# Three of sixteen scan states get their input product from ScalarE and TensorE instead of VectorE

## The edit

For states 6, 8 and 14 the product of du and B is no longer made by `drive`. TensorE turns du so that tokens lie on the partitions (`turn_du`, in slots 0 and 1) and turns B likewise (`turn_b`, slot 2); ScalarE keeps both in SBUF (`keep_duT`, `keep_bt`) and scales the rows of turned du by a column of turned B, four instructions of 128 x 256 a state (`scale_b`, slots 3, 4 and 5); TensorE turns each product back into pD by eight transposes (`turn_back`), after the scan of the step before. `spread_b` and `drive` run for the 13 other states. Besides, the statistics of the batch after next move on VectorE from slot 9 to slot 5, the normalized skip rows on ScalarE from slot 7 to slot 6 behind the first copy of the residual projection, one correction matmul of B from slot 9 to slot 10, and the last of the four scatters of a batch on GpSimd goes one step later. Some waits are adapted. The diff, without the adapted waits of other stages:

```diff
 
+        turned_in = (6, 8, 14)
+        others = [n for n in range(NS) if n not in turned_in]
+        ORD, TRN = len(others), len(turned_in)
+        bt = sb("bt", [P, JT, NS])
+        ms = sb("ms", [P, 2, JT, DI])
+        duT = az[:].rearrange("p (j c) -> p j c", j=JT)
+        ms_of = [ms[:, 0], zt[:].rearrange("p (j c) -> p j c", j=JT), ms[:, 1]]
+
+        def ordinal(b, n):
+            return b * ORD + others.index(n)
+
         pY = ctx.enter_context(nc.psum_tensor("pY", [P, HALF * L], F32))
         pB = [bank("pB0"), bank("pB1")]
 
...
                     act.wait_ge(S["delta_ready"], b)
+                    act.wait_ge(S["tm_ps"], (b - 1) * TRN + 2)
                 act.wait_ge(S["dt_ps"], 2 * b + h + 1)
                 nc.scalar.activation(zt[:, h * L:(h + 1) * L], pP[:], ACT.Identity,
...
                                      ).then_inc(S["ln_ready"], 1)
+
+            def keep_bt(b):
+                act.wait_ge(S["bt_ps"], b + 1)
+                nc.scalar.activation(bt[:], pQ[:, 0:JT * NS].rearrange("p (j n) -> p j n", j=JT),
+                                     ACT.Copy).then_inc(S["bt_ready"], 1)
+
+            def keep_duT(b, half):
+                if half == 0:
+                    act.wait_ge(S["delta_ready"], b + 1)
+                act.wait_ge(S["dut_ps"], 2 * b + half + 1)
+                nc.scalar.activation(duT[:, 2 * half:2 * half + 2],
+                                     pQ[:].rearrange("p (j c) -> p j c", j=2), ACT.Copy
+                                     ).then_inc(S["dut_ready"], 1)
+
+            def scale_b(b, i):
+
+                if i == 0:
+                    act.wait_ge(S["bt_ready"], b + 1)
+                    act.wait_ge(S["dut_ready"], 2 * b + 2)
+                    if not early(b, 1):
+                        act.wait_ge(S["tm_ps"], b * TRN)
+                for j in range(JT):
+                    last = nc.scalar.activation(
+                        ms_of[i][:, j], duT[:, j], ACT.Identity,
+                        scale=bt[:, j, turned_in[i]:turned_in[i] + 1])
+                last.then_inc(S["ms_ready"], 1)
 
             def decay(b, p, n):
                 g = b * NS + n
...
                 elif slot == 6:
-                    pre_res(b, p, 0)
                     pre_res(b, p, 1)
                 elif slot == 7:
                     pre_silu(b, p)
...
                     ahead = following(b, p, n, AHEAD)
                     if ahead:
                         decay(*ahead)
+                    if n in (1, 2):
+                        keep_duT(b, n - 1)
+                    elif n == 3:
+                        keep_bt(b)
+                        scale_b(b, 0)
+                    elif n == 4:
+                        scale_b(b, 1)
+                    elif n == 5:
+                        scale_b(b, 2)
                     if not early(b, 1):
                         post(b - 1, 1 - p, n)
-                    if n == 7:
+                    if not late(b, 1):
+                        if n == 6:
+                            pre_res(b + 1, 1 - p, 0)
+                            skip(b, p)
+                        pre(b + 1, 1 - p, n)
+                    elif n == 6:
                         skip(b, p)
-                    if not late(b, 1):
-                        pre(b + 1, 1 - p, n)
                     if not late(b, 2):
                         norm(b + 2, p, n)
 
...
                         pre_du(b + 1, 1 - p)
                     if not early(b, 2):
                         k, j = n // JT, n % JT
-                        if j == 0:
-                            scatter(b - 2, p, k, 0)
-                            scatter(b - 2, p, k, 1)
-                        elif j < JT - 1:
-                            scatter(b - 2, p, k, j + 1)
+                        lead = k < TOPK - 1
+                        for i in range(JT):
+                            if j == (max(i - 1, 0) if lead else min(i + 1, JT - 1)):
+                                scatter(b - 2, p, k, i)
 
             nc.gpsimd.memset(hT[:, 0:TAPS - 1], 0.0).then_inc(S["w_pool"], 1)
             nc.gpsimd.memset(dA[:, :, L:L + 1], 0.0).then_inc(S["w_pool"], 1)
...
             def pre_stats(b, p):
                 dve.wait_ge(S["xa_in"], b * 16 + 16)
-                if not early(b, 2):
-                    dve.wait_ge(S["skip_ready"], b - 1)
                 stats(xa, st, S["pre"], b * PRE)
                 aggregate(mv[:, b % 4], st, S["var_ready"])
 
...
                     dve.wait_ge(S["du_ready"], b + 1)
-                dve.wait_ge(S["b_ps"], g + 1)
+                i = ordinal(b, n)
+                dve.wait_ge(S["b_ps"], i + 1)
                 if not early(g, 1):
                     dve.wait_ge(S["h_done"], g)
                 nc.vector.tensor_tensor(
                     pD[:].rearrange("p (h l) -> p h l", h=HALF), du[:, p],
-                    pB[n % 2][:].rearrange("p (o l) -> p o l", o=1).to_broadcast([P, HALF, L]),
+                    pB[i % 2][:].rearrange("p (o l) -> p o l", o=1).to_broadcast([P, HALF, L]),
                     ALU.mult).then_inc(S["dbu_ready"], 1)
 
             def scan(b, n):
                 g = b * NS + n
-                dve.wait_ge(S["dbu_ready"], g + 1)
+                if n in turned_in:
+                    dve.wait_ge(S["tm_ps"], b * TRN + turned_in.index(n) + 1)
+                else:
+                    dve.wait_ge(S["dbu_ready"], ordinal(b, n) + 1)
                 dve.wait_ge(S["da_ready"], g + 1)
                 if not early(g, RING):
                     dve.wait_ge(S["hc_ready"], g - RING + 1)
...
                         post_hot(b - 1)
                     elif n == 15:
                         post_sum(b - 1, 1 - p)
-                if n == 9 and not late(b, 2):
+                if n == 5 and not late(b, 2):
                     pre_stats(b + 2, p)
 
             def heavy(b, p, n):
                     scan(b, n)
                     light(b, p, n)
                     after = following(b, p, n, 1)
-                    if after:
+                    if after and after[2] not in turned_in:
                         drive(*after)
                     heavy(b, p, n)
 
...
                    ).then_inc(done, 1)
 
             def spread_b(b, p, n):
-                g = b * NS + n
+                i = ordinal(b, n)
                 if n == 0:
                     pe.wait_ge(S["s_ready"], b + 1)
-                if not early(g, 2):
-                    pe.wait_ge(S["dbu_ready"], g - 1)
-                mm(pB[n % 2][:], sel[:, n, :], bcs[:, p], start=True, stop=True
+                if not early(i, 2):
+                    pe.wait_ge(S["dbu_ready"], i - 1)
+                mm(pB[i % 2][:], sel[:, n, :], bcs[:, p], start=True, stop=True
                    ).then_inc(S["b_ps"], 1)
+
+            def turn_b(b):
+                pe.wait_ge(S["dut_ready"], 2 * b + 2)
+                for j in range(JT):
+                    last = nc.tensor.transpose(pQ[:, j * NS:(j + 1) * NS],
+                                               bcf[0:NS, j * P:(j + 1) * P], ident[0:NS, 0:NS])
+                last.then_inc(S["bt_ps"], 1)
+
+            def turn_du(b, p, half):
+                if half == 0:
+                    pe.wait_ge(S["du_ready"], b + 1)
+                    if not early(b, 2):
+                        pe.wait_ge(S["rk_done"], b - 1)
+                else:
+                    pe.wait_ge(S["dut_ready"], 2 * b + 1)
+                for i in range(2):
+                    j = 2 * half + i
+                    for h in range(HALF):
+                        last = nc.tensor.transpose(pQ[:, i * DI + h * P:i * DI + (h + 1) * P],
+                                                   du[:, p, h, j * P:(j + 1) * P], ident[:])
+                last.then_inc(S["dut_ps"], 1)
+
+            def turn_back(b, n):
+
+                i = turned_in.index(n)
+                pe.wait_ge(S["ms_ready"], b * TRN + i + 1)
+                pe.wait_ge(S["h_done"], b * NS + n)
+                for h in range(HALF):
+                    for j in range(JT):
+                        last = nc.tensor.transpose(
+                            pD[:, h * L + j * P:h * L + (j + 1) * P],
+                            ms_of[i][:, j, h * P:(h + 1) * P], ident[:])
+                last.then_inc(S["tm_ps"], 1)
 
             def gather_state(b, n, h):
                 g = b * NS + n
...
                 elif pre and slot == 9:
                     pre_bc(b + 1, 1 - p)
                 elif pre and slot == 10:
+                    pre_less(b + 1, 1 - p, 0, S["hi_ready"], S["mid_ps"])
                     pre_dt(b + 1, 1 - p, 0)
                 elif post and slot == 11:
                     post_xnT(b - 1)
                     pre_res(b + 1, 1 - p, 1)
                 elif pre and slot == 8:
                     pre_dr(b + 1, 1 - p)
-                elif pre and slot == 9:
-                    pre_less(b + 1, 1 - p, 0, S["hi_ready"], S["mid_ps"])
                 elif pre and slot == 10:
```

(24 more changed lines are left out.)

## The program it belongs to

```python
def _selective_scan(u, delta, A, B, C, D):
    deltaA = jnp.exp(jnp.einsum('bld,dn->bldn', delta, A))
    deltaBu = jnp.einsum('bld,bln,bld->bldn', delta, B, u)
    def step(h, inp):
        dA, dBu, Ct = inp
        h = dA * h + dBu
        y = jnp.einsum('bdn,bn->bd', h, Ct)
        return (h, y)
    ...
    return y + u * D
```

## Baseline

| what | value |
|---|---|
| time, median of 3 runs | 1705.47 us (1705.09 to 1708.14) |
| the profiled execution: its time, its span | 1705.5 us, 1703.7 us |
| busy in the span: PE, DVE, ACT, POOL | 1422.9, 1412.5, 1083.5, 1264.6 us |
| mean granted TensorE clock | 0.952 of full speed |

### One profiled run, no edit

The page is one execution under the profiler, slowest core; times in us unless marked ns, Lnnn a source line. Parts: engine busy times, 40 slices in busy tenths (PEclk is TensorE's granted clock), DMA queues, the critical chain, the costliest instruction groups (busy, mean ns, idle before and its releaser), DMA issues. The chain is left out here.

```text
span 1703.7 us, 27193 instructions
## 1 busy us (share of the span) xinstructions
PE 1422.9 (84%) x7023; PEld 825.4 (48%) x7023; DVE 1412.5 (83%) x2037; ACT 1083.5 (64%) x2195; POOL 1264.6 (74%) x1105
## 2 busy tenths in 40 slices
PE   3588889888888898888888888774399999999966
PEld 1233334333333343333333433332399989999932
DVE  3699999999999999999999989894277777777735
ACT  2765865866757667667576676655266666666635
POOL 3166688888888888888888878897477766667753
PEclk9699999999999999999999999987699999999989
DMA  6121222232323222323232223222444444444356
GB/s 75 58 75 59 91 90 102 86 119 78 111 84 108 92 102 86 116 80 111 82 105 98 100 86 104 81 79 94 126 128 126 132 126 130 129 129 125 108 229 265
DMA packets 120666, 183.33 MB, mean 108 GB/s; under 512 B 47603, under 2 KB 97407, under 8 KB 110278
## 3 DMA queue, kind: packets, MB, share of 16 engines
q1 hardware_dynamic: 95622, 133.56, 24.9%
q0 software_dynamic: 21440, 42.26, 7.3%
q10 hardware_dynamic: 3456, 5.79, 1.0%
HBM read 127.01 MB, written 56.47 MB: 108 GB/s over the span
## 5 line engine op out<-in xcount | busy, mean ns | idle before, releaser
L760 POOL TENSOR_TENSOR hc<-hs_wd,cs_bd 128x1024 f32<-128x1024 f32 x256 | 604.2, 2360 | 109.0 <-DVE hs_wd L941 67.6
L941 DVE TENSOR_TENSOR_SCAN hs_wd<-dA,pD 128x1024 f32<-128x1024 f32 x256 | 585.0, 2285 | 7.8
L1258 PE MATMUL pY<-hc,ident 128*128 128x512 f32 x1024 | 504.8, 611 | 2.8 <-POOL hc L760 2.0
L1505 POOL DMA_INDIRECT expert_out<-yo,xr x286 | 284.7, 995 | 132.2 <-issue 97.4
L930 DVE TENSOR_TENSOR pD<-du,pB 128x1024 f32<-128x1024 f32 x256 | 313.9, 1226 | 34.6 <-PE pB L1249 10.6
L1258 PEld LDWEIGHTS pY<-hc,ident 128*128 128x128 f32 x1024 | 197.4, 197 | 193.7 <-issue 175.8
L570 ACT ACTIVATE dA<-delta,a_neg 128x512 f32<-128x512 f32 x256 | 182.6, 713 | 136.8 <-DVE hs_wd L941 82.0
L822 POOL DMA_INDIRECT expert_rows<-rows,slu x224 | 226.7, 1012 | 51.5 <-issue 47.6
L1567 DVE TENSOR_SCALAR ut<-pU,bu 128x256 f32<-128x256 f32 x286 | 125.4, 479 | 121.0 <-PE pU L1635 120.7
L573 ACT ACTIVATE dA<-delta,a_neg 128x511 f32<-128x511 f32 x256 | 181.0, 707 | 0.0
L1651 PE MATMUL pO<-hs_wd,it 128*128 x1144 | 174.1, 288 | 0.0
(11 more groups left out here) (218 smaller groups left out, 2016.2 us busy)
## 6 DMA issues: line engine op xcount, KB each, us to landing
cs_bd<-c_rows SPq DMA_DIRECT2D x64, 1024.0 KB, 4.7
xr<-expert_rows SPq DMA_DIRECT2D x143, 194.0 KB, 2.5
yk<-expert_out SPq DMA_DIRECT2D x16, 1024.0 KB, 7.1
expert_out<-yo,xr POOLq DMA_INDIRECT x286
xa<-in_L_attn_x_dram SPq DMA_DIRECT2D x16, 256.0 KB, 2.9
xb<-in_L_attn_x_dram SPq DMA_DIRECT2D x16, 256.0 KB, 3.2
x_mid<-x1s SPq DMA_DIRECT2D x16, 256.0 KB, 2.5
xm<-x_mid SPq DMA_DIRECT2D x16, 256.0 KB
```

The source lines that it names most:

```text
L760: nc.gpsimd.tensor_tensor(hc[:, n % RING].rearrange("p (h l) -> p h l", h=HALF), hs[:, n % RING].rearrange("p (h l) -> p h l", h=HALF), cs ...
L941: nc.vector.tensor_tensor_scan(hs[:, n % RING], dA[:, n % RING], pD[:], 0.0, ALU.mult, ALU.add).then_inc(S["h_done"], 1)
L1258: last = mm(pY[:, h * L:(h + 1) * L], ident[:], hc[:, n % RING, h * L:(h + 1) * L], start=(n == 0), stop=(n == NS - 1))
L1505: nc.gpsimd.indirect_dma_start(yk_d, bass.IndirectOffsetOnAxis(ap=ids[:, u, sx, ID:ID + 1], axis=0), yo[:, u % 4, sx, :], None, bounds_che ...
```

## On the chip

Run time stayed within half a per cent, down by 0.4%.

The changed kernel takes 1701.70 us (median of 18 runs, 1696.73 to 1705.93) against 1708.41 us for the kernel before (18 runs, 1704.03 to 1714.54): 0.996 of the time, 95% interval 0.9949 to 0.997. It is faster, by 6.7 us; 37 us had been forecast, and the time lies above the stated range (1645 to 1694 us).

What follows compares the result with a forecast made beforehand. VectorE was taken to bound the sixteen scan batches of about 67.9 us; gains of 1.2, 0.9 and 0.2 us at states 14, 8 and 6 summed to 2.3 us a batch, 37 us in all, giving 1668 us (range 1645 to 1694).

Steps and rivals of the forecast that it cites:

- VectorE bounds the scan stage: Scan stage, sixteen batches of about 67.9 us: VectorE, busy 64.35 us of a batch, sets the batch's length.
- Three products of 1.226 us leave VectorE: States 6, 8 and 14: each loses a VectorE product, about 1.27 us with its gap, at most 3.8 us a batch.
- ScalarE has room for its part: ScalarE, busy 46.41 us a batch, can take twelve scalings and three copies, some 7 to 8 us.
- Eight transposes take about 1.3 us: Between scans: TensorE's eight transposes need about 1.3 us with latency and start only when the scan before has ended.
- For state 8 the gain: Before state 8 VectorE does the 1.10 us residual, so some 0.3 us stays open; gain 0.9 us a batch.
- the routing work covers all: Before state 14: VectorE's routing work fills the whole time of the transposes; gain 1.2 us a batch.
- For state 6, put at 0.2 us: Before state 6: transposes stand behind TensorE's late convolution matmuls, so most of the gain is lost; 0.2 us remains.
- 1.2 us at state 14: Step before state 14: the gain per batch expected there, with routing work covering the transposes.
- The way to the other side: TensorE, 63 us of ordered work, delays sums and spreads: batch 69 us, kernel about 1723 us; slower given 0.11.

## Review

### Why the prediction missed

The forecast was 1668 us, 2.3 us less a batch; 1701.7 us was measured, and the fourteen middle batches did not change in sum (958.59 us before, 958.52 us after).

- **VectorE bounds the scan stage: half right.** With the three products left out and nothing in their place the kernel took 1656.6 us, and the step from scan 7 to 8 fell from 4.47 to 3.22 us, so time on VectorE does shorten a batch (TensorE had 2.2 us less to do in a batch there, too). But with 3.4 us of TensorE's sums left out in the kernel before, VectorE's work untouched, it took 1690.2 us instead of 1708.2. Part of the batch was TensorE's already, and VectorE's busy time alone, 64.35 of 67.9 us, did not show it. (The stretches of 67.9 us that the forecast read as batches are not quite batches: the fourteen in the middle take 68.5 us on the mean, the first and the last about 60.)
- **Three products of 1.226 us leave VectorE: right.** Its products fell by 38.9 us in the 700 us looked at. In the same stretch it waited 35.6 us for the transposes back. That exchange is the outcome.
- **ScalarE has room for its part: right.** Leaving out its scaling in all batches but the first changed nothing (1702.6 us against 1701.7).
- **Eight transposes take about 1.3 us: right in size** (1.04 us and the hand-over). The step that failed is the one that took this length for what decides: it let the transposes start when the scan before has ended, and asked for TensorE's work ahead of them at state 6 only. In a batch of 67.6 us they start 1.5, 0.95 and 5.5 us after that scan, because the convolution, the sums over the states and the routing's matmuls stand ahead of them. For state 8 the gain was put at 0.9 us and was 0.16. For state 14, "the routing work covers all" was put at 1.2 us; in that batch it was 0.04, where VectorE is done at 473.02 us and TensorE only comes to the transposes at 473.14, and on the mean of the fourteen batches that step grew by 0.43 us. For state 6, put at 0.2 us, the step grew by 0.78 us on the mean and the removal of the statistics from a later step gave 1.00 back: 0.2, as put, though it is -0.2 in batches whose clock fell at the start and +0.7 in those where it fell late, so the agreement is partly luck.
- **1.2 us at state 14 was not to be had there.** With the three products left out and nothing in their place the step from scan 13 to 14 still took 8.44 us instead of 8.93. VectorE waits 0.86 us in it for the router's product from TensorE (0.52 before), and its sum for delta is held up by GpSimd (2.55 us where it takes about 1.2 by itself).
- **The way to the other side** that was named, TensorE with 63 us of work in order falling behind, is the mechanism that ruled. It took the whole gain of the middle batches; it did not make them longer, so the kernel is not slower.

The main cause: TensorE had no free time where the transposes were put. Its busy time rose from 59.0 to 62.45 us a batch, every one of the three products came late, and VectorE's saved time turned into waiting for them. Taking 3.4 us of other work from TensorE brought the changed kernel from 1701.7 to 1671.1 us, and the same cut only 17.9 us in the kernel before; with it the transposes for state 8 began 0.14 us after the scan before instead of 0.95. Moving the transposes to the head of their slots alone did not help (1707.1 us): VectorE waited for those of state 8 as long as before, 1.01 us, and the wait for the others moved to a later spread of B, in part under the lower clock told of below. The Trainium skill, in "TensorE: Matmul & The Clock Gate", section "Step-by-step: what each phase is for", says that only weight loads are pulled ahead and that "The MATMULs themselves stay in program order"; this trace agrees, each group of transposes begins where the matmuls ahead of it are through (those for state 6 begin at 438.01 us, where the convolution, begun at 436.29 us, runs out).

What the kernel did gain, 6.7 us, is seen for 4.3 us in the two batches at the ends, where TensorE lacks a neighbour batch's work: 61.62 to 58.91 us for the first, 1.6 us for the last. In the last batch state 8 gains what was forecast, 0.9 us (4.47 to 3.54 us); in the first, which has no residual to do there, that step grew by 0.7 us and the one to state 14 became 2.2 us shorter.

A second thing lies over this, and the forecast has no term for it: TensorE's clock. In both kernels it fell to 1.2 GHz in every middle batch, either at the start, behind a wait for VectorE (2.3 us in most batches before, 1.9 us after), or in steps 10 to 12, behind a wait for ScalarE (1.77 and 1.55 us); one batch after has it at both places. Compared at the same place, the change brought nothing in batches of the first kind (67.6 us in both kernels) and 0.5 us in those of the second (69.0 to 68.5). In the changed kernel a drop at the start makes TensorE come 0.8 us later to the transposes for state 6, so without one a batch would take about 66.8 us there (an estimate, 67.6 less 0.8; no such batch was seen). With the transposes at the head of their slots twelve batches had the late drop and took 68.4 us, and two had none and took 66.7; filling that wait with matmuls whose result is not used took the late drop away and brought this version from 1707.1 to 1687.0 us, 14.7 us below the changed kernel. By that estimate most of these 14.7 us are the clock's and not the order's. Filling the waits of the changed kernel without moving the transposes was not tried, so how the lost gain divides between load and clock stays open in part.

### What to carry to other kernels

Before work is moved from the busiest engine to another, follow the other engine's program from the point where the work may start to the point where it will stand: what is ahead of it in the queue counts, not the length of the work. An engine whose busy time is 87% of the batch has little to give, and a control that takes some work from it in the kernel before tells beforehand whether it is a limit already. Where an idle gap of TensorE is followed by a lower granted clock, fill it before judging the order of the work, look whether the clock then falls behind another gap, and compare batches whose clock fell at the same place.

### What the runs showed of the hardware

TensorE's clock fell behind a short wait. In the changed kernel TensorE idled for 1.56 us up to 728.09 us, waiting for ScalarE's copy of B, and worked on. Windows of that stretch (start and end, length, busy us and instructions of TensorE, its weight loads, VectorE, ScalarE and GpSimd, then the granted clock as a share of full speed, DMA share, GB/s):

```profile
726.00:729.40 3.40, 1.84 (x6) 0.50 (x5) 3.26 (x3) 3.37 (x9) 3.22 (x2) 1.00 0.24 83
729.40:730.40 1.00, 1.00 (x3) 0.35 (x2) 1.00 (x1) 0.76 (x2) 0.50 (x3) 0.82 0.00 0
730.40:733.80 3.40, 3.40 (x6) 1.06 (x4) 3.26 (x3) 2.42 (x6) 3.23 (x2) 0.55 0.09 29
```

At 0.55 of full speed nearly the whole stretch ran at 1.2 GHz, and the four records of a sum took 3.40 us instead of 1.88. It does not happen in every batch behind the same wait: nine of the fourteen middle batches have the drop there, and six have one behind a wait of 1.91 us at their start, a wait that the others have too (one batch has both). With the wait for the copy of B filled, the clock stayed at full speed behind it in all fourteen middle batches of that version (66.68 to 67.45 us, where a batch with the drop took 68.4); in six of them it fell behind the wait of 1.19 us in step 13, which cost 0.4 to 0.8 us. What decides between the batches with and without stayed open.

VectorE's sum for delta, whose two large inputs both lie in SBUF, was held up by GpSimd. It lasts 2.55 us in one batch of the changed kernel (at 470.47 us), between 1.35 and 3.28 us in other batches and kernels where GpSimd was at work on a multiplication of the states, and about 1.2 us where GpSimd had none under way. Whenever it started while GpSimd was in such a multiplication, it ended 1.1 us after that multiplication did. Two rows of the timeline of the changed kernel, run with four half sums less on TensorE (start, length, engine, line):

```profile
590.34 2.36 POOL L813 TENSOR_TENSOR hc<-hs_wd,cs_bd 128x1024 f32<-128x1024 f32 x1 [0.83 <-PE pY L1351]
...
592.43 1.35 DVE L971 SCALAR_TENSOR_TENSOR delta<-zt,az 128x1024 f32<-128x1024 f32 x1
```

GpSimd ended at 592.70, VectorE at 593.78. The Trainium skill, in "SBUF — State Buffer", section "Who interferes with whom", calls the port pair that the two engines share an exclusive lock, and says that a VectorE instruction with two SBUF inputs contends with a GpSimd instruction that reads SBUF; the trace agrees, with 1.08 us from the end of GpSimd's instruction to that of VectorE's. The scans and `drive` read one operand from PSUM and kept to 2.25 to 2.29 and 1.20 to 1.24 us throughout.
